# Two-layer cross attention: another order of work in the first and last batches, and the quadrant moves spread over several queues

### Which function is being tuned?

```python
def layer0(x, x_2):                       # x, x_2: (16, 256, 512); all weights float32
    g_x     = conv1x1(g_w, g_b, x_2).T        # (b, 512, 128)
    theta_x = conv1x1(theta_w, theta_b, x).T  # (b, 512, 128)
    phi_x   = conv1x1(phi_w, phi_b, x_2)      # (b, 128, 512)
    W  = einsum('bnc,bcm->bnm', theta_x, phi_x) / 512
    y  = einsum('bnm,bmc->bnc', W, g_x).T
    wy = conv1x1(w_w, w_b, y)
    return gamma * (wy - mean) * rsqrt(var + 1e-5) + beta + x

def layer1(x1, x2):                       # D = 32
    q = einsum('bcn,dc->bnd', x1, Wq) + bq
    k = einsum('bcn,dc->bdn', x2, Wk) + bk[:, None]
    v = einsum('bcn,dc->bdn', x2, Wv) + bv[:, None]
    attn = softmax(einsum('bnd,bdm->bnm', q, k), axis=2)
    return einsum('bcm,bnm->bcn', v, attn) + x1

out = layer1(layer0(x, ctx_2048), ctx_2048)
```

### What was edited?

The sixteen moves of a batch are divided among queues by `quads_of`: batch 0 has eight on SyncE and eight on GpSimd, batch 14 six on SyncE, five on ScalarE and five on GpSimd, and each of the remaining batches eleven on SyncE and five on ScalarE, where they are issued after `save_t1_high`. In the last round `attend` does all products with `pt_h` for both column halves first and those with `pt_l` after (`attend_high`, `attend_low`); the last low part of batch 14 is computed by VectorE instead of GpSimd, and `save_pt_high` stands partly before the exponentials. The two halves of the last batch swap their accumulator banks. In rounds -1, 0 and 1 the projection `pgv` 0 is done one round earlier, `project_q` and `project_k` and the saves are in another order, the split of `ctx` for batch 2 moves from ScalarE to VectorE and its load is issued before the spread of `k`. In the loop the value product is cut at other steps around `t1`, `wy`, `project_k` and `project_q`, and VectorE does `turn` 2 before `save_theta_low`.

```diff
+        def quad_home(b, q, m):
+            return pt_raw[b.parity][m * BLOCK:(m + 1) * BLOCK, q]
+        def quad_turned(q, m):
+            return turned[q * BLOCK:(q + 1) * BLOCK, m].rearrange("p i j n -> p i (j n)")
+        def quads_of(b, queue):
+            quads = [(q, m) for q in range(QUADS) for m in range(QUADS)]
+            if is_slot(b, 0):
+                parts = {"sync": quads[:8], "gpsimd": quads[8:]}
+            elif is_slot(b, B - 2):
+                parts = {"sync": quads[:6], "scalar": quads[6:11], "gpsimd": quads[11:]}
+            else:
+                parts = {"sync": quads[:11], "scalar": quads[11:]}
+            return parts.get(queue, [])
+        def wait_moved(eng, b):
+            whole = 16 * QUADS * QUADS
+            short = 16 * len(quads_of(b, "gpsimd")) if is_slot(b, B - 2) else 0
+            eng.wait_ge(pt_moved[b.parity], (b.pair() + 1) * whole - short)
+            if is_slot(b, 0) or is_slot(b, B - 2):
+                eng.wait_ge(pool_moved[0 if is_slot(b, 0) else 1], 16 * len(quads_of(b, "gpsimd")))
...
                     sp.wait_ge(ptl_saved, count(b.plus(-2), NT, NT))
-                for q in range(QUADS):
-                    for m in range(QUADS):
-                        sp.dma_start(pt_raw[b.parity][m * BLOCK:(m + 1) * BLOCK, q],
-                                     turned[q * BLOCK:(q + 1) * BLOCK, m].rearrange("p i j n -> p i (j n)")
-                                     ).then_inc(pt_moved[b.parity], 16)
+                for q, m in quads_of(b, "sync"):
+                    sp.dma_start(quad_home(b, q, m), quad_turned(q, m)
+                                 ).then_inc(pt_moved[b.parity], 32 if is_slot(b, 0) else 16)
...
             def slot(b):
                 if is_slot(b, -1):
+                    load_ctx(b.plus(3))
                     spread_k(b.plus(1))
-                    load_ctx(b.plus(3))
                     load_x(b.plus(3))
...
                 elif is_slot(b, B - 1):
...
+            def move_quadrants(b):
+                pool.wait_ge(turned_done, count(b, NT, NT))
+                for q, m in quads_of(b, "gpsimd"):
+                    pool.dma_start(quad_home(b, q, m), quad_turned(q, m)).then_inc(pool_moved[0 if is_slot(b, 0) else 1], 16)
             def save_pt_low(d):
-                for i in range(NT):
+                for i in range(NT - 1 if is_slot(d, B - 2) else NT):
                     pool.wait_ge(pth_saved, count(d, NT, i + 1))
...
                     split_x(b.plus(2))
+                if is_slot(b, 0) or is_slot(b, B - 2):
+                    move_quadrants(b)
...
+            def move_quadrants(b):
+                act.wait_ge(turned_done, count(b, NT, NT))
+                if is_at_least(b, 2):
+                    act.wait_ge(ptl_saved, count(b.plus(-2), NT, NT))
+                for q, m in quads_of(b, "scalar"):
+                    act.dma_start(quad_home(b, q, m), quad_turned(q, m)).then_inc(pt_moved[b.parity], 16)
...
                 elif is_slot(b, 0):
-                    split_high(b.plus(2))
+                    save_v_high(a, 0)
                     exponential(b, 0)
                     exponential(b, 1)
-                    save_v_high(a, 0)
+                    save_v_high(a, 1)
+                    exponential(b, 2)
+                    save_theta_high(a)
+                    exponential(b, 3)
+                    save_mt(a)
+                    normalise(b, 2)
+                    save_v_high(a.plus(1), 2)
+                    save_t1_high(a)
+                    normalise(b, 3)
+                    save_v_high(a.plus(1), 3)
+                    split_x_high(b.plus(2))
+                    save_q(a)
+                    save_k(a.plus(1))
+                    save_v_high(a.plus(1), 0)
+                elif is_slot(b, 1):
+                    exponential(b, 0)
+                    exponential(b, 1)
                     save_v_high(a, 1)
...
                     save_theta_high(a)
+                    save_mt(a)
                     normalise(b, 2)
+                    save_t1_high(a)
                     normalise(b, 3)
-                    save_mt(a)
-                    save_v_high(a.plus(1), 2)
-                    save_t1_high(a)
-                    split_x_high(b.plus(2))
-                    save_v_high(a.plus(1), 3)
-                    save_q(a)
-                    save_k(a.plus(1))
-                elif is_slot(b, 1):
-                    exponential(b, 0)
-                    exponential(b, 1)
-                    save_v_high(a, 0)
-                    exponential(b, 2)
-                    exponential(b, 3)
-                    save_v_high(a, 1)
-                    save_pt_high(d, 0)
-                    save_theta_high(a)
-                    normalise(b, 2)
-                    save_pt_high(d, 1)
-                    normalise(b, 3)
-                    save_pt_high(d, 2)
-                    save_pt_high(d, 3)
-                    save_mt(a)
-                    save_t1_high(a)
+                    for i in range(NT):
+                        save_pt_high(d, i)
+                    move_quadrants(b)
                     split_high(b.plus(2))
...
                 elif is_slot(b, B - 1):
+                    save_pt_high(d, 0)
+                    save_pt_high(d, 1)
                     exponential(b, 0)
+                    save_pt_high(d, 2)
                     exponential(b, 1)
-                    save_pt_high(d, 0)
+                    save_pt_high(d, 3)
                     exponential(b, 2)
                     exponential(b, 3)
-                    for i in range(1, NT):
-                        save_pt_high(d, i)
                     normalise(b, 2)
...
                     save_t1_high(a)
+                    move_quadrants(b)
                     if is_at_most(b, B - 3):
...
+            def split_high(b):
+                dve.wait_ge(ctx_loaded[b.parity], (b.pair() + 1) * 16)
+                nc.vector.tensor_copy(ctx_h[b.parity][:], ctx_sb[b.parity][:]).then_inc(ctx_h_done, 1)
...
+            def save_last_pt_low(d):
+                i = NT - 1
+                dve.wait_ge(pth_saved, count(d, NT, NT))
+                nc.vector.tensor_tensor(pt_l[d.parity][:, i, :].rearrange("p (q n) -> p q n", q=QUADS), raw_tile(d, i),
+                                        pt_h[d.parity][:, i, :].bitcast(F32).rearrange("p (q n) -> p q n", q=QUADS),
+                                        ALU.subtract).then_inc(ptl_last_saved, 1)
...
                     save_pgv(a.plus(1), 3)
+                    split_high(a.plus(2))
                 elif is_slot(b, 0):
-                    for j in range(NT):
-                        row_max(b, j)
+                    row_max(b, 0)
+                    row_max(b, 1)
                     save_pgv(a, 0)
+                    row_max(b, 2)
+                    save_pgv(a, 1)
+                    row_max(b, 3)
                     row_inverse(b, 0)
-                    save_pgv(a, 1)
+                    save_theta_low(a)
+                    row_inverse(b, 1)
                     normalise(b, 0)
                     normalise(b, 1)
-                    row_inverse(b, 1)
-                    save_theta_low(a)
+                    save_t1_low(a)
                     turn(b, 0)
                     turn(b, 1)
-                    save_t1_low(a)
+                    for c in range(CK):
+                        save_x1(a, c)
                     turn(b, 2)
...
                     save_pgv(a.plus(1), 3)
-                    for c in range(CK):
-                        save_x1(a, c)
+                    save_pgv(a.plus(1), 0)
                 elif is_slot(b, 1):
...
                         row_max(b, j)
-                    save_pgv(a, 0)
+                    save_pgv(a, 1)
                     row_inverse(b, 0)
+                    save_theta_low(a)
+                    row_inverse(b, 1)
                     normalise(b, 0)
                     normalise(b, 1)
-                    save_pgv(a, 1)
-                    row_inverse(b, 1)
-                    save_theta_low(a)
-                    for j in range(NT):
+                    turn(b, 0)
+                    save_t1_low(a)
+                    for j in range(1, NT):
                         turn(b, j)
-                    save_t1_low(a)
-                    save_out(d, 0)
                     for c in range(CK):
                         save_x1(a, c)
+                    save_out(d, 0)
                     save_out(d, 1)
                 elif is_slot(b, B - 1):
...
                     normalise(b, 1)
+                    save_last_pt_low(d)
                     row_inverse(b, 1)
+                    save_pt_low_half(b, 0)
                     save_out(d, 0)
-                    save_pt_low_half(b, 0)
+                    save_pt_low_half(b, 1)
                     save_out(d, 1)
-                    save_pt_low_half(b, 1)
                     for h in range(2):
...
                     save_pgv(a, 3)
```

(97 more changed lines are left out.)

### What does the profiler show before the change?

How to read it: one execution, slowest core, us unless ns; L and a number is a source line. 1 busy time by engine, 2 the same in 40 slices (tenths; PEclk the granted TensorE clock), 3 DMA queues, 4 the chain that set the end, 5 groups by cost and what they waited for, 6 DMA issues and landing times.

```text
span 323.2 us, 5711 instructions
## 1 busy us (share of the span) xinstructions
PE 305.1 (94%) x1811; PEld 219.2 (68%) x1811; DVE 219.1 (68%) x436; ACT 198.2 (61%) x457; POOL 150.5 (47%) x95
## 2 busy tenths in 40 slices
PE   8997759999999999999999999999999999999396
PEld 4766437776767777676767677676777767675186
DVE  4767774785849587585949678584958768595333
ACT  5578463774848566674857577484956668480621
POOL 0532227174653818265562817465381827550320
PEclk9999998999999999999999999999999999999789
DMA  7350355444656446473645646473645546433302
GB/s 268 122 166 16 74 136 153 120 166 104 185 142 187 133 110 210 101 231 93 203 115 140 190 102 219 106 227 95 181 138 141 179 103 219 106 106 81 116 32 97
DMA packets 28322, 45.34 MB, mean 140 GB/s; under 512 B 5904, under 2 KB 6672, under 8 KB 28304
## 3 DMA queue, kind: packets, MB, share of 16 engines
q1 hardware_dynamic: 28016, 45.05, 47.8%
q10 hardware_dynamic: 288, 0.07, 0.1%
HBM read 17.83 MB, written 8.39 MB: 81 GB/s over the span
## 4 chain that ended last, share of the span: by engine, by line
PE 65%; DVE 15%; SPq 6%; issue 5%; ACT 5%; DMA 3%; POOL 1%; DVEq 0%
PE pv_ps L972 24%; PE ring_ps L825 14%; PE pv_ps L825 6%; SPq L299 5%; PE ring_ps L903 5%; DVE negmax L630 5%; PE s_ps L944 4%; DVE phig L651 3%; DVE v_l L654 3%; PE ring_ps L839 3%; DVE turned L646 2%; PE s_ps L931 2%; PE ring_ps L912 2%; DMA pt_raw<-turned 1%; DMA ctx_sb<-ctx_dram 1%
## 5 line engine op out<-in xcount | busy, mean ns | idle before, releaser
L369 POOL TENSOR_TENSOR pt_l<-pt_raw,pt_h 128x512 fp32r<-128x512 f32 x60 | 76.6, 1290 | 119.8 <-ACT pt_h L453 118.4
L679 DVE SCALAR_TENSOR_TENSOR out_sb<-pv_ps,vec,x 128x512 f32<-128x512 f32 x30 | 22.5, 751 | 59.4 <-PE pv_ps L972 59.4
L972 PE MATMUL pv_ps<-pt_h,v_h 128*128 128x512 f32 x120 | 48.7, 406 | 7.7 <-ACT pt_h L453 7.7
L442 ACT ACTIVATE s_ps<-s_ps,negmax 128x512 f32<-128x512 f32 x60 | 40.0, 668 | 24.7 <-DVE negmax L630 24.7
L972 PE MATMUL pv_ps<-pt_h,v_l 128*128 128x512 f32 x120 | 53.8, 448 | 0.0
L972 PE MATMUL pv_ps<-pt_l,v_h 128*128 128x512 f32 x120 | 50.7, 422 | 0.8 <-POOL pt_l L369 0.6
L359 POOL TENSOR_TENSOR x_l<-x_sb,x_h 128x1024 fp32r<-128x1024 f32 x16 | 38.3, 2395 | 16.9 <-DVE x_h L580 10.7
L353 POOL TENSOR_TENSOR ctx_l<-ctx_sb,ctx_h 128x1024 fp32r<-128x1024 f32 x15 | 36.0, 2398 | 21.8 <-ACT ctx_h L414 21.8
L630 DVE TENSOR_REDUCE negmax<-s_ps 128x1 f32<-128x512 f32 x64 | 39.8, 684 | 8.9 <-PE s_ps L944 8.9
L453 ACT CAST pt_h<-pt_raw 128x512 fp32r<-128x512 f32 x60 | 37.3, 627 | 7.6 <-DMA pt_raw<-turned 7.6
L646 DVE STREAM_TRANSPOSE turned<-s_ps 128x512 f32<-128x512 f32 x60 | 40.2, 692 | 0.0
(11 more groups left out here) (124 smaller groups left out, 582.9 us busy)
## 6 DMA issues: line engine op xcount, KB each, us to landing
pt_raw<-turned SPq DMA_DIRECT2D x240, 64.0 KB, 2.0
x_sb<-x_dram SPq DMA_DIRECT2D x16, 512.0 KB, 4.7
ctx_sb<-ctx_dram SPq DMA_DIRECT2D x15, 512.0 KB, 3.9
out_dram<-out_sb SPq DMA_DIRECT2D x30, 256.0 KB, 2.3
k_rep<-k_rep SPq DMA_DIRECT2D x48, 64.0 KB, 2.0
ctx_sb<-ctx_dram SPq DMA_DIRECT2D x2, 256.0 KB, 3.2
pgv_raw<-w_pgv_dram SPq DMA_DIRECT2D x2, 256.0 KB, 3.6
out_dram<-out_sb SPq DMA_DIRECT2D x4, 128.0 KB, 1.7
```

The source lines that it names most:

```text
L369: nc.gpsimd.tensor_tensor(pt_l[d.parity][:, i, :].rearrange("p (q n) -> p q n", q=QUADS), raw_tile(d, i), pt_h[d.parity][:, i, :].bitcast( ...
L442: nc.scalar.activation(softmax_home(b, j), s_ps[j][:], ACT.Exp, bias=negmax[:, j:j + 1], accum_out=rowsum[:, j:j + 1]).then_inc(exp_done, 1)
L679: nc.vector.scalar_tensor_tensor(out_sb[d.parity][:, c, :], pv_ps[c][:], vec[:, COL_BV + c:COL_BV + c + 1], x1[d.third][:, c, :], ALU.add, ...
L972: last = nc.tensor.matmul(pv_ps[c][:], v[third][:, i, c * P:(c + 1) * P], pt[p][:, i, :], start=(step == 0), stop=(step == 3 * NT - 1))
```

### How long did it take before?

| what | before |
|---|---|
| median of 3 runs (lowest to highest) | 325.07 us (324.39 to 326.43) |
| profiled execution, its own time | 324.96 us |
| its span | 323.2 us |
| TensorE busy | 305.1 us (94%) |
| VectorE busy | 219.1 us (68%) |
| ScalarE busy | 198.2 us (61%) |
| GpSimd busy | 150.5 us (47%) |
| granted TensorE clock, mean | 0.984 |
| sixteen `pt_raw` moves a batch, all on SyncE's queue | 240 of 64 KB, 2.0 us from issue to landing |

### What was expected?

The prediction took TensorE to set the loop's pace, so only the ends could gain: 325.1 - 7.5 (tail) - 4 (head) = 313.6 us, with the loop nearly free. Range 309.5 to 318.5 us.

### Did it help?

Change in run time: -5.6%.

The changed kernel takes 307.21 us (median of 4 runs, 306.51 to 307.37) against 325.0 us in the same comparison (median of 4, 324.39 to 326.43): ratio 0.9443, 95% interval 0.9408 to 0.9477, or 17.8 us less. The forecast was 313.6 us, with a range down to 309.5: the direction was right and the gain a third too small.

What follows compares the result with a forecast made beforehand.

Steps and rivals of the forecast that it cites:

- the two ends: Head and tail of the kernel, where TensorE waits for moved probabilities: the whole gain, 7.5 us at the tail, 4 at the head.
- the loop as fixed: Twelve loop rounds: TensorE busy 18.36 of 18.40 us, nothing in the change shortens that, so they stay.
- Tail: Batch 14's moves on three queues: 6.2 us less issue, 5.41 us standstill gone, with faster products and high-first order 7.5 us.
- most of 1.6 us of slow products: Tail: thirteen products after the standstill take 0.36 us each against 0.235 later; a busy engine regains most of 1.6 us.
- Head: First batch's moves on two queues cut 5 us of issue; next query released earlier, VectorE's work not shortened: 4 us.
- The strongest way to slower: Loop: ScalarE's issues cost twice, 6.3 us a round, delaying context and query splits some 2 us; about 337 us; slower 0.04.
- the forecast's margin: Loop: five moves cost ScalarE 3.2 us against 2.91 us of waiting; query save about 0.3 us late, still ahead of scores.

### Why the forecast had the direction and the two ends right, and the size wrong

**The main cause of what was measured.** Three gains make up nearly all of the 18.5 us of span: 8.2 in the last round, 6.5 in the loop, 3.5 in the head. The last round gains because TensorE no longer stands for 5.41 us before the value products of the next-to-last batch. That takes both the moves on three queues and an order in which ScalarE copies the moved data first. With the changed kernel's moves for that batch put back on one queue the kernel took 313.96 us, with the old order of the last round put back 312.61 us, against 307.21 us with both. The loop gains by two changes on TensorE alone, `project_k` next to `project_q` and an earlier start of `product_mt`: with nothing but these in the kernel before, it took 318.81 us against 325.6 in the same comparison, and its loop 214.4 us against 221.2.

**Where it was wrong.** The forecast took the loop as fixed: TensorE was busy 18.36 of 18.40 us, "Nothing in the change shortens that work", so the twelve rounds should stay. That step failed, and it is worth 6.5 us, more than the whole miss of 17.8 - 11.5 = 6.3 us. The same 111 products now take 17.78 us. Busy time held two things that are no work. First, `project_k` and `project_q` use 32 columns of the array, and each way there and back between full-size products costs time; with four value products between them there were two such visits, now there is one. The piece from the end of `wy` to the scores fell from 4.42 to 4.09 us, and with only the two groups put apart again it was 4.43 and the kernel took 311.81 us against 307.21. Second, `product_mt` waited for the low part of v though it reads only the sums with the bias. Its weight loads waited 6.0 us in 13 rounds, a row that stood in the page before and was not used; after the change the product ahead of it starts 0.23 us before it, not 0.44. That share is read from the traces, since no run changed this wait alone. The new order of the two groups stands in the diff above; the edit of `product_mt`'s wait belongs to the change too, though the diff as printed leaves its lines out. The forecast passes over both.

**Rival for the loop.** That the second queue made the rounds shorter is refuted: with the loop's moves all on SyncE again the kernel took 305.83 us (305.34 to 307.82), with every loop round at 17.76 to 17.80 us.

**Tail: 7.5 us forecast, 8.2 found.** The size held, its make-up didn't. The forecast gave 5.41 us of standstill and most of 1.6 us of slow products to the queues, and about 0.5 to the order that does the high parts first. Three queues with the old order brought 2.1 us, the new order with one queue 2.5, both together 8.2. Two waits lay one behind the other at TensorE's first product, for the moves and for ScalarE's two exponentials, and taking away one leaves the other. And a standstill is paid twice: with the old order on three queues TensorE stood 2.91 us, then the products started 0.43 us apart for some 5 us instead of 0.235, at a granted clock of 0.50. In the kernel before it was 0.50 from 303.7 to 309.0 us; in the changed one the last round's mean is 0.98. The Trainium skill, DMA: Bandwidth & Descriptors, Issuing engines are not separate DMA queues, says that several issuing engines save only the time of issue, usually small beside the transfer. The trace agrees with the first half: issue fell from 10.03 to 3.74 us, and a move still takes 2.0 to 2.3 us to land. On the second, one move's issue of 0.63 us is a third of its 2.0 us; sixteen issues in a row were 10.03 us, five times what the last move then took to land.

**Head: 4 us forecast, 3.5 found.** The size held, and the mechanism in part. The forecast counted 5 us less issue for the first batch's moves on two queues. The second queue is needed: with only those moves put back on one queue the kernel took 309.89 us, and its scores of batch 2 began at 59.35 us, against 54.85 with two queues and 58.38 in the kernel before. In four other kernels with the same head they began at 55.20 to 55.73 us, which makes the head's gain 2.7 to 3.2 us. What was not foreseen is that the moves no longer decide it: ScalarE reaches its copy at 44.89 us and doesn't wait, and the first value product starts only 0.26 us earlier than before. What got shorter is the way from it to those scores, 9.20 us instead of 12.47, with the products `mt` and `t1` now done ahead of it. How much the new order of the head carries is open, since two queues with the old order were not run.

**The strongest way to slower**, that issuing a move costs ScalarE twice what it costs SyncE and holds up the loop, didn't come. ScalarE issues a move in about 0.65 us, as SyncE does, not in twice that. But the forecast's margin was thin: the query's save lost all of the 2.91 us of idle time before it, and in two of twelve rounds, in which the issue took 4.06 and 4.21 us instead of 3.24, it held the scores back by 0.6 us.

### What carries over to other kernels?

A bottleneck engine that is busy 99.8% of a round still has room if its instructions hold changes of shape and waits inside what is counted as busy: read the distance between the starts of like products, not the busy share, and look at the waits of the weight loads. Where several short transfers are issued in a row by one engine, count the issue; it may be longer than the transfer. Where two waits stand before the same work, taking away one leaves the other: each half of the change to the last round brought 2.1 to 2.5 us, both together 8.2.

### What was not expected of the hardware?

The granted clock after a short stop is not the same in each execution. In round 1 the changed kernel's profiled execution shows 1.00 and 18.13 us, and that of the kernel with batch 14's moves on one queue, which does the same there and stops for the same 1.65 and 0.57 us, shows this (window of round 1, and products from its timeline):

```profile
36.00:55.70 19.70, 16.21 (x93) 11.12 (x92) 11.09 (x21) 11.97 (x27) 12.20 (x12) 0.91 0.62 170
```

```profile
47.62 0.63 PE L881 MATMUL ring_ps<-theta_h,t_l 128*128 128x512 f32 x1
48.05 0.63 PE L881 MATMUL ring_ps<-theta_h,t_h 128*128 128x512 f32 x1
```

The products start 0.43 us apart where the same two start 0.24 us apart in the changed kernel, as at the lower of the two levels of the clock, 1.2 in place of 2.4 GHz, and the round takes 19.69 us. Three of the other kernels with an unchanged head had 19.26 to 19.71 us there too, so that 1.1 to 1.6 us of the changed kernel's round 1 in its profile is luck. It began that round 0.7 to 0.9 us later than they did, so that 0.4 to 0.9 us of it are left at the scores of batch 2. GpSimd issued its moves in 0.51 us each (eight in 4.07), slightly faster than SyncE's 0.63 to 0.70, with 2.3 us to landing against 2.0.
